# First three weight tiles issued from ScalarE's queue, index and bias behind x tile 2

**Profiler page.** One profiled execution on the slowest core, in us unless ns is written; L12 is line 12 of the kernel. 1 busy time (PEld: TensorE's weight loads), 2 busy tenths in 40 slices (PEclk: granted clock), 3 DMA queues, 4 the chain that ended last, 5 costly groups with the idle time before them and its releaser, 6 DMA issues.

```text
span 206.7 us, 2635 instructions
## 1 busy us (share of the span) xinstructions
PE 202.0 (98%) x977; PEld 169.4 (82%) x977; DVE 48.3 (23%) x76; ACT 37.9 (18%) x61; POOL 76.8 (37%) x61
## 2 busy tenths in 40 slices
PE   7999999999999999999999999999999999999993
PEld 4788898888888889888888889888888888988882
DVE  1796932611100002341110000261110000125111
ACT  3334732920000003910000000860000000100000
POOL 0622377269985001999720000599800000000000
PEclk9999999999999999999999999999999999999999
DMA  5999547870059300061155600033011000006111
GB/s 127 356 393 391 184 141 292 238 272 24 27 163 408 118 0 0 0 255 54 68 203 176 288 0 0 0 132 147 26 51 51 0 0 0 0 0 254 51 51 51
DMA packets 10199, 25.79 MB, mean 125 GB/s; under 512 B 1488, under 2 KB 1488, under 8 KB 9808
## 3 DMA queue, kind: packets, MB, share of 16 engines
q1 hardware_dynamic: 8784, 20.98, 28.0%
q0 software_dynamic: 1408, 4.72, 6.7%
HBM read 17.31 MB, written 8.39 MB: 124 GB/s over the span
## 4 chain that ended last, share of the span: by engine, by line
PE 96%; DMA 2%; DVE 1%; issue 0%; SPq 0%
PE acc L322 85%; PE acc L328 4%; PE h L356 4%; PE h L354 4%; DMA x_sb<-w 2%; DVE x_sb L307 0%; DVE w_hi L281 0%; SPq L124 0%
## 5 line engine op out<-in xcount | busy, mean ns | idle before, releaser
L322 PE MATMUL acc<-x_hi,w_hi 128*128 128x512 f32 x256 | 84.6, 391 | 0.3
L322 PE MATMUL acc<-x_hi,w_lo 128*128 128x512 f32 x256 | 84.3, 390 | 0.0
L322 PE MATMUL acc<-x_lo,w_hi 128*128 128x512 f32 x256 | 84.1, 389 | 0.0
L322 PEld LDWEIGHTS acc<-x_hi,w_lo 128*128 128x128 f32 x256 | 48.1, 188 | 10.1
L322 PEld LDWEIGHTS acc<-x_hi,w_hi 128*128 128x128 f32 x256 | 47.9, 189 | 10.2 <-issue 0.6
L322 PEld LDWEIGHTS acc<-x_lo,w_hi 128*128 128x128 f32 x256 | 48.1, 188 | 9.6
L190 POOL TENSOR_TENSOR x_lo<-x_sb,x_hi 128x512 fp32r<-128x512 f32 x24 | 30.2, 1304 | 48.1 <-ACT x_hi L213 42.8
L307 DVE SCALAR_TENSOR_TENSOR x_sb<-acc,bias_sb,x_sb 128x512 f32<-128x512 f32 x32 | 22.6, 747 | 67.1 <-PE acc L328 67.1
L240 ACT ACTIVATE hs<-h 128x512 fp32r<-128x512 f32 x4 | 2.4, 598 | 124.2 <-PE h L356 124.2
L300 DVE SCALAR_TENSOR_TENSOR hs<-h,hs 32x512 fp32r<-32x512 f32 x8 | 5.5, 690 | 81.4 <-ACT hs L240 81.3
L204 POOL TENSOR_TENSOR b_rows<-b_raw,b_rows 64x1024 fp32r<-64x1024 f32 x8 | 19.4, 2454 | 4.4 <-ACT b_rows L234 4.2
(11 more groups left out here) (17 smaller groups left out, 35.0 us busy)
## 6 DMA issues: line engine op xcount, KB each, us to landing
out<-x_sb SPq DMA_DIRECT2D x32, 256.0 KB, 2.1
x_sb<-x SPq DMA_DIRECT2D x3, 2048.0 KB, 7.7
x_sb<-w SPq DMA_DIRECT2D x16, 256.0 KB, 6.8
x_sb<-x SPq DMA_DIRECT2D x8, 256.0 KB, 5.4
a_raw<-lora_a,a_at POOLq DMA_INDIRECT x8, 3.7
b_raw<-lora_b,b_at POOLq DMA_INDIRECT x8, 5.6
idx_sb<-idx SPq DMA_DIRECT2D x1, 4.0 KB, 3.0
bias_sb<-bias SPq DMA_DIRECT2D x1, 4.0 KB, 2.8
```

Source lines behind the costliest of these rows:

```text
L322: nc.tensor.matmul(acc[BANK[j]][:], w_part[:, k, j * P:(j + 1) * P], x_part[:, buf, k, :], start=start, stop=False)
```

**Timings so far.**

| What | us |
|---|---|
| time, median of three runs | 209.22 (208.86 to 209.54) |
| profiled execution's span | 206.7 |
| TensorE busy in the span | 202.0 (98%) |
| VectorE, ScalarE, GpSimd busy | 48.3, 37.9, 76.8 |
| first rounding of a weight tile on VectorE | starts 4.44, takes 0.43 |
| first rounding of an x tile on ScalarE | starts 3.86, takes 0.63 |
| weight loads of TensorE waited for x_hi | 0.5 in all, once |

**Task.**

```python
base_out = jnp.einsum('bti,oi->bto', x, W) + b
A = lora_As[adapter_mapping]
Bm = lora_Bs[adapter_mapping]
lora_h = jnp.einsum('bti,bir->btr', x, A)
lora_out = jnp.einsum('btr,bro->bto', lora_h, Bm)
return x + base_out + lora_out * 2.0
```

**Patch.** ScalarE issues weight tiles 0, 1 and 2 as its first work, ahead of its first activation. SyncE issues x tiles 0, 1 and 2 one behind the other, then the index and the bias, and from tile 3 on x and weight tiles in turn as before. No amount of data and no computation changes.

```diff
+EARLY = 3
...
             for k in range(TILES):
                 sp.dma_start(x_sb[:, 0, k, :], x[0, :, k * N:(k + 1) * N]).then_inc(x0_loaded[k], 16)
-                sp.dma_start(w_raw[:, k, :], w[0, k]).then_inc(w_loaded[k], 16)
-                if k == 0:
+                if k >= EARLY:
+                    sp.dma_start(w_raw[:, k, :], w[0, k]).then_inc(w_loaded[k], 16)
+                if k == EARLY - 1:
                     sp.dma_start(idx_sb[:], idx.to_broadcast([P, BATCH])).then_inc(idx_loaded, 16)
                     sp.dma_start(bias_sb[:], bias).then_inc(bias_loaded, 16)
...
         @block.scalar
         def _(act):
+
+            for k in range(EARLY):
+                nc.scalar.dma_start(w_raw[:, k, :], w[0, k]).then_inc(w_loaded[k], 16)
+
             def x_high(buf, k):
                 nc.scalar.activation(x_hi[:, buf, k, :], x_sb[:, buf, k, :], ACT.Copy).then_inc(x_hi_done, 1)
```

**Outcome.** Run time went up by 0.79%.

The changed kernel takes 210.95 us (median of five, 210.86 to 211.09) against 209.28 us for the kernel before. The ratio is 1.0079, with a 95% interval of 1.0066 to 1.0093. It is slower by 1.7 us, and the time lies outside the forecast range.

What follows compares the result with a forecast made beforehand. The prediction took TensorE to bound the kernel, busy 202.0 of 206.7 us. Savings of 0.27 + 0.07, about 0.35 us, led to a forecast of 208.9 us, range 208.3 to 209.5.

Steps and rivals of the forecast that it cites:

- The index goes out half a microsecond later, which the gathers have room for: Index transfer on SyncE's queue: issued about 0.5 us later, with room for that in the gathers, so no loss.
- x tile 0 still lands near 3.86: Start of the kernel: ScalarE's three issues and 1.28 us table load end by about 3.5 us, before x tile 0 lands.
- way to the slower side: Start: x tile 0 shares transfer engines, lands over 1 us later; first products about 0.9 us later, 210.1 us; chance slower 0.09.
- TensorE waits 0.27 us for x tile 1, and the change takes that wait away: Contraction tile 1: starts at 8.35 instead of 8.08, waiting for x tile 1; earlier issue removes the 0.27 us.
- The gain of about 0.35 us: Whole kernel: 0.27 us at contraction tile 1 plus 0.07 at the first product, 0.17% of the time.
- An earlier first product for up to 0.13 us: After the warm-up products, 4.88 to 5.01 us: at most 0.13 us to be had, perhaps half of it gained.

**Why the prediction was wrong.**

The main cause of the slowdown is the index. Behind x tiles 1 and 2, with three weight tiles in flight on the other queue, it landed at 8.47 us, where VectorE came to it at 6.31 (8.49 less its wait of 2.18). VectorE then waited 2.18 us with the remainder of weight tile 0 behind that wait in its program, and TensorE waited 1.87 us for the remainder. Two runs show it from both sides. With the index and the bias moved behind the third pair of x and weight tiles in the kernel before, and nothing else changed, the kernel took 210.78 us (ratio 1.0075), as much as the whole change (1.0079). With all transfers of the change kept and only the address work taken out of VectorE's way, it took 208.44 us (0.9970).

- **The index goes out half a microsecond later, which the gathers have room for: this step failed.** It had two faults. It looked at the issue, which moved by 0.46 us (1.68 to 2.14), and not at the landing. The index landed 6.33 us after its issue instead of 3.0, so the landing moved by 3.8 us, to 8.47. And it asked the wrong consumer. The gathers did have room: with the addresses made later still, at 8.92 us, the kernel was fastest. The first to wait for the index was VectorE, which had the weight remainder for TensorE behind it. In the kernel before the index landed at about 4.7 us and VectorE came to it at 5.45, so no idle time stood ahead of the address instructions and the room was only about 0.8 us; the program order in the source shows the rest.
- The order of landing agrees with what the Trainium skill says in "DMA: Bandwidth & Descriptors", section "Queues, rings and completion order": each DMA engine consumes the descriptors of one ring in ring order. The index followed x tile 2, which was rounded from 7.96 us, and landed at 8.47.
- **x tile 0 still lands near 3.86: wrong.** With three weight tiles on the second queue beside it, its rounding started at 4.82, 0.96 us later. The first products started 0.56 us later, of which 0.35 was left at the second group (the first group took 1.00 us from start to start, against 1.21 before). With only weight tile 0 on the second queue the rounding started at 4.35. The prediction had this as its way to the slower side, but with a first product 0.9 us late and 210.1 us; the right direction, a smaller part than the index, and not why the range was missed: with the address work out of VectorE's way the same transfers gave 208.44 us, inside the range of 208.3 to 209.5.
- That x tile 0 was ready later for the tiles beside it agrees with the Trainium skill, "DMA: Bandwidth & Descriptors", section "Issuing engines are not separate DMA queues": transfers from different engines run on the same 16 engines and interleave, so a second issuer only saves issue time.
- **TensorE waits 0.27 us for x tile 1, and the change takes that wait away: the wait was there, but it was put down to the wrong tile.** In the kernel before, the rounding of x tile 1 ended at 7.77 us (7.14 plus 0.63), in time for contraction tile 1 at 8.08. What came last was weight tile 1, whose rounding on VectorE ended at 8.20, 0.15 us before TensorE's first product of the tile at 8.35:

```profile
7.77 0.43 DVE L281 CAST w_hi<-x_sb 128x512 fp32r<-128x512 f32 x1 [1.38 <-DMA x_sb<-w]
...
8.32 0.77 PEld L322 LDWEIGHTS acc<-x_hi,w_hi 128*128 128x128 f32 x4 [0.52 <-ACT x_hi L213]
```

The profile names the rounding of x tile 1 (`ACT x_hi`) at TensorE's load, but that had been over for 0.55 us. The same 0.14 to 0.15 us from the end of weight tile 1's rounding to the product stand in two other profiles: 8.59 to 8.73 in the kernel before with the later addresses, and 9.30 to 9.45 with weight tile 0 alone on the second queue. The change brings weight tile 1 forward as well, so the wait could go all the same, which is luck. x tile 1 itself, issued some 1.4 us earlier, was rounded only 0.33 us earlier (6.81 against 7.14).
- **The gain of about 0.35 us: there, but covered by the wait of 1.87 us.** With the address work out of the way, weight tile 1 was rounded from 7.09 us, TensorE kept its pitch, and the kernel gained 0.3% (ratio 0.9970); the same address order without the changed transfers gained nothing (0.9996). The ratio makes the gain about 0.6 us (0.3 to 1.0), the medians 0.89 (209.33 to 208.44). The executions of both kernels are spread, and the medians fall in different parts of the spread: fastest against fastest it is 0.56 us (208.65 to 208.09), slowest against slowest 0.27 (209.50 to 209.23). What adds to the wait of 0.27 us was not separated.
- **An earlier first product for up to 0.13 us: did not come.** The start moved the other way, for the reason given above.

How late the index lands goes with the number of 256 KB tiles ahead of it in its queue or on the other one. With two (the kernel before, and with weight tile 0 alone on the second queue) it landed at about 4.7 us; with four (behind x tile 0, three weight tiles on the second queue) at 6.4; with six at 8.47 where three of them were on the second queue, and at 8.34 where none was. That these bytes alone set the landing was not tried, and with four tiles there was a stretch in which the index was under way while the engines moved little, as the last section shows.

**What to carry to other kernels.**

When a small transfer is moved behind large ones, take its new landing time from the large tiles ahead of it and beside it, not from its issue; here each cost it about 0.9 us, an estimate from the landings at 4.7, 6.4 and 8.4 us with two, four and six tiles. Then ask which engine meets its wait first and what stands behind that wait in the same engine's program. Place work that needs a late input after the work that the bottleneck engine needs; here that one move turned a loss of 0.8% into a gain of 0.3%. A second queue brought the issues forward but not the data by as much: the tile needed first, issued at the same time, was ready 0.5 to 1.0 us later for the tiles beside it. And where a profile names what ended a wait, look up when that ended: here it had been over for 0.55 us, and another tile came last.

**What the runs showed of the hardware.**

In one stretch while the index and the bias, 4 KB each, were in flight, the DMA engines stood nearly empty. With the two behind x tile 0, weight tiles 0 to 2 on the second queue, and x tile 1 and all three weight tiles issued by 2.6 us, the engines were busy for 0.13 of the microsecond from 4 to 5 us and moved 33 GB/s; of the 109 packets in it 94 were under 512 B. The windows of that run (us, busy of each engine, granted clock, DMA share, GB/s):

```profile
3.00:4.00 1.00, 1.00 (x6) 0.72 (x5) 0.00 (x0) 0.45 (x1) 0.00 (x0) 1.00 0.93 314
4.00:5.00 1.00, 0.88 (x5) 0.30 (x2) 0.13 (x1) 0.30 (x1) 0.00 (x0) 1.00 0.13 33
5.00:6.00 1.00, 0.56 (x3) 0.50 (x4) 0.86 (x2) 0.33 (x1) 0.00 (x0) 1.00 0.66 210
```

The kernel before shows 86 GB/s in the same microsecond, with 152 of 192 packets under 512 B. In the changed kernel, whose index lands later, that microsecond has 264 GB/s and the dip comes from 7 to 8 us (258 GB/s, 296 of 418 packets under 512 B). That the two small transfers cause the gap, and why large packets on the other queue did not fill it, was not tried and stays open.

After the wait for the index TensorE's granted clock fell in some executions. With all tiles on SyncE's queue and the index behind the third pair, two of six executions took 212.3 and 212.7 us instead of 210.5 to 210.9, with a mean granted clock of 0.992 instead of 0.998 to 1.0. The profiled one is the first of them: after TensorE had stood 1.81 us, to 9.38, it was granted 0.50, the level of 1.2 GHz, from 10 to 12 us:

```profile
8.00:9.00 1.00, 0.00 (x0) 0.00 (x0) 0.64 (x3) 0.00 (x0) 0.00 (x0) 1.00 0.92 308
9.00:10.00 1.00, 0.62 (x2) 0.54 (x3) 1.00 (x3) 0.28 (x1) 0.99 (x1) 0.74 0.76 264
10.00:11.00 1.00, 1.00 (x4) 0.80 (x3) 1.00 (x3) 0.35 (x1) 0.69 (x2) 0.50 0.98 297
```

Two groups of four products then took 1.79 and 1.71 us from start to start, where 0.91 is usual. The changed kernel stood as long (1.87 us) and was granted 1.00 throughout in its profile, so the wait alone does not decide it.
